# Two float32r parts for q and k, with two heads in the 64-row halves of TensorE's array

**Trace summary.** How to read it: one execution, slowest core, us unless ns; L and a number is a source line. 1 busy time by engine, 2 the same in 40 slices (tenths; PEclk the granted TensorE clock), 3 DMA queues, 4 the chain that set the end, 5 groups by cost and what they waited for, 6 DMA issues and landing times.

```text
span 1639.0 us, 21594 instructions
## 1 busy us (share of the span) xinstructions
PE 1425.7 (87%) x6624; PEld 502.0 (31%) x6624; DVE 1104.9 (67%) x1224; ACT 869.8 (53%) x1185; POOL 922.3 (56%) x728
## 2 busy tenths in 40 slices
PE   3789989899899989989898899989989998898884
PEld 1223323333233332323333233333323333232232
DVE  4666676866777676776867667676777768675422
ACT  2035556465555646456564545645555564555652
POOL 3046676665666556565655556655565656565741
PEclk8689999999999999999999899999999999998996
DMA  6665536254543525354362545425363451441120
GB/s 160 116 113 115 111 102 111 85 115 79 123 103 103 109 82 116 81 113 100 103 120 83 113 86 110 103 96 104 78 138 75 107 107 59 93 93 41 48 65 13
DMA packets 141656, 158.61 MB, mean 97 GB/s; under 512 B 26720, under 2 KB 104304, under 8 KB 141424
## 3 DMA queue, kind: packets, MB, share of 16 engines
q1 hardware_dynamic: 113088, 105.72, 33.6%
q10 hardware_dynamic: 28480, 51.65, 9.3%
HBM read 104.87 MB, written 35.65 MB: 86 GB/s over the span
## 4 chain that ended last, share of the span: by engine, by line
PE 49%; DMA 12%; DVE 12%; SPq 11%; issue 8%; ACT 5%; POOL 2%; ACTq 0%; DVEq 0%; POOLq 0%
PE ring L516 8%; PE ring L456 8%; PE ring L532 7%; PE att L546 7%; PE ring L501 7%; SPq L352 6%; DMA shift<-neg_max 6%; PE den L557 5%; PE ring L449 5%; DVE row_max L962 5%; SPq L321 4%; ACT probs L601 3%; DMA parts_k<-split 2%; PE ring L495 2%; DMA q_stack<-shift 2%
## 5 line engine op out<-in xcount | busy, mean ns | idle before, releaser
L800 POOL TENSOR_TENSOR pairs<-probs 128x512 f32<-128x512 f32 x512 | 668.2, 1312 | 566.2 <-ACT probs L601 565.7
L962 DVE TENSOR_REDUCE row_max<-ring 128x2 f32<-128x1024 f32 x512 | 620.6, 1217 | 203.6 <-PE ring L532 200.2
L601 ACT ACTIVATE probs<-ring 128x1024 f32<-128x1024 f32 x512 | 518.9, 1022 | 395.9 <-PE ring L516 390.9
L516 PE MATMUL ring<-q_stack,k_stack 100*128 100x512 bf16 x1024 | 316.5, 392 | 66.4 <-DMA q_stack<-shift 23.3
L532 PE MATMUL ring<-k_stack,q_stack 97*128 97x512 bf16 x1024 | 323.5, 400 | 43.4 <-ACT probs L601 16.6
L546 PE MATMUL att<-probs,values 128*32 128x512 f32 x2048 | 280.2, 620 | 5.3 <-ACT probs L601 5.3
L516 PEld LDWEIGHTS ring<-q_stack,k_stack 100*128 100x128 bf16 x1024 | 75.0, 98 | 387.7 <-issue 248.2
L532 PEld LDWEIGHTS ring<-k_stack,q_stack 97*128 97x128 bf16 x1024 | 93.1, 100 | 206.7 <-ACT probs L601 46.2
L557 PE MATMUL den<-pairs,pick 128*32 128x512 f32 x1024 | 147.5, 650 | 0.0
L501 PE MATMUL ring<-probs2T,values 128*128 128x512 f32 x256 | 118.3, 606 | 2.3 <-issue 2.3
L456 PE MATMUL ring<-w1v_sb,ctx_v 128*128 128x256 f32 x256 | 78.7, 475 | 38.4 <-DVE row_max L962 38.4
(11 more groups left out here) (77 smaller groups left out, 1304.5 us busy)
## 6 DMA issues: line engine op xcount, KB each, us to landing
q_stack<-parts_q SPq DMA_DIRECT2D x192, 128.0 KB, 4.2
k_stack<-parts_k SPq DMA_DIRECT2D x192, 128.0 KB, 6.8
xs<-x_dram ACTq DMA_DIRECT2D x32, 512.0 KB, 3.3
ctx_v<-ctx_dram ACTq DMA_DIRECT2D x32, 512.0 KB, 3.2
parts_q<-split SPq DMA_DIRECT2D x32, 384.0 KB, 3.1
parts_k<-split SPq DMA_DIRECT2D x32, 384.0 KB, 3.0
ctx_k<-ctx_dram ACTq DMA_DIRECT2D x16, 512.0 KB, 4.5
mean<-raw SPq DMA_DIRECT2D x256, 32.0 KB, 2.0
```

The costliest lines, as they stand in the source:

```text
L516: last = nc.tensor.matmul(ps[:, j, :], k_stack[p][0:ROWS, head, kb * P:kb * P + P], q_stack[p][0:ROWS, head, :], start=True, stop=True)
L601: nc.scalar.activation(probs[sub % 2][:, i, :, :], slot("st", b, t), ACT.Exp, scale=SCALE)\
L800: nc.gpsimd.tensor_tensor(out=pairs[sub % 2][:, i, :], in0=probs[sub % 2][:, i, 0, :], in1=probs[sub % 2][:, i, 1, :], op=ALU.add).then_in ...
L962: nc.vector.reduce_max(row_max[:, t // 16, 2 * (t % 16):2 * (t % 16) + 2], slot("mx", b + 1, t), axis=AX.X).then_inc(max_done.sem, 1)
```

**Starting point.**

- time, median of 3 runs: 1638.4 us (1635.53 to 1640.0)
- profiled execution: time, span: 1641.1 us, 1639.0 us
- TensorE matmul busy: 1425.7 us (87%)
- VectorE busy: 1104.9 us (67%)
- GpSimd busy: 922.3 us (56%)
- ScalarE busy: 869.8 us (53%)
- row maximum on VectorE, 128x1024, x512: 620.6 us, 1217 ns each
- exponential on ScalarE, 128x1024, x512: 518.9 us, 1022 ns each
- pair sums on GpSimd, 128x512, x512: 668.2 us, 1312 ns each
- chain that ended last: TensorE, DMA, VectorE, SyncE's queue: 49%, 12%, 12%, 11%

**Task.**

```python
# layer 0, per batch element
q, k, v = Wq @ x + bq, Wk @ ctx + bk, Wv @ ctx + bv        # [256, 512], split into 16 heads of 16 channels
attn = softmax(where(mask, (q / 4).T @ k, -inf))            # [16, 512, 512]
mean, ex2 = attn @ v, attn @ (v * v)
std = sqrt(relu(ex2 - mean * mean))
x1 = (masked_instance_norm(x, mask) * std + mean) * mask
# layer 1, per batch element
q, k, v = W1q @ x1 + b1q, W1k @ ctx + b1k, W1v @ ctx + b1v  # depth 32, 32, 256
out = v @ softmax(q.T @ k).T + x1
```

**Change tried.** q and k are split into two float32r parts. Three products of parts, the mask row and two shift rows make 51 rows per head, so that head h sits in rows 0 to 50 and head h + 8 in rows 64 to 114 of the same stack column. The two matmuls of a call are then two heads with the same block of keys (or queries), each on its own 64 rows; before, they were two blocks of one head on 100 rows (97 in `maxima`). The steps are reordered so that a group of four heads goes through the key blocks one after the other; GpSimd's pair sums become half as many of twice the size, and the attention matmuls of a first key block follow two steps after its exponentials start. The third part's operations on ScalarE and GpSimd, and the extra parts of the negated maximum on VectorE, are gone. The stack loads remain twelve transfers per half with the same bytes, in runs of 2 KB where they were 1 KB; the shift rows come in two transfers where there was one.

```diff
-PARTS = 3
-Q_PARTS = (0, 1, 0, 1, 0, 2)
-K_PARTS = (0, 0, 1, 1, 2, 0)
+PARTS = 2
+Q_PARTS = (0, 1, 0)
+K_PARTS = (0, 0, 1)
+STRIP = 64
...
-        split, rest = sb("split", [P, CH, PARTS, T], bf16), sb("rest", [P, T], fp32)
-        q_stack = [sb(f"q_stack{p}", [P, HEADS, T], bf16) for p in range(2)]
+        split = sb("split", [P, CH, PARTS, T], fp32r)
+        q_stack = [sb(f"q_stack{p}", [P, HALF, T], fp32r) for p in range(2)]
...
-                    for j, part in enumerate(order):
-                        src = parts_dram[n][p][part, half * P:half * P + P, :]
-                        sp.dma_start(stack[D * j:D * j + D, here, :], src.rearrange("(h d) t -> d h t", d=D))\
-                            .then_inc(stack_in[half].sem, 16)
+                    for a in range(2):
+                        for j, part in enumerate(order):
+                            row, ch = STRIP * a + D * j, P * a + P // 2 * half
+                            src = parts_dram[n][p][part, ch:ch + P // 2, :]
+                            sp.dma_start(stack[row:row + D, here, :].bitcast(fp32),
+                                         src.rearrange("(h d) t -> d h t", d=D)).then_inc(stack_in[half].sem, 16)
...
             def scores(b, p, t):
-                sub, i = divmod(t, GROUP)
-                head, kp = GROUP * (sub // 2) + i, sub % 2
+                g, kb, pair = t // 8, t // 2 % 4, t % 2
...
-                for j in range(2):
-                    kb = 2 * kp + j
-                    last = nc.tensor.matmul(ps[:, j, :], k_stack[p][0:ROWS, head, kb * P:kb * P + P],
-                                            q_stack[p][0:ROWS, head, :], start=True, stop=True)
+                for a in range(2):
+                    rows = slice(STRIP * a, STRIP * a + ROWS)
+                    last = nc.tensor.matmul(ps[:, a, :], k_stack[p][rows, PAIRS * g + pair, kb * P:kb * P + P],
+                                            q_stack[p][rows, PAIRS * g + pair, :], start=True, stop=True)
...
             def maxima(b, o, t):
-                for j in range(2):
-                    qb = 2 * qp + j
-                    last = nc.tensor.matmul(ps[:, j, :], q_stack[o][0:ROW_MAX, head, qb * P:qb * P + P],
-                                            k_stack[o][0:ROW_MAX, head, :], start=True, stop=True)
+                for a in range(2):
+                    rows = slice(STRIP * a, STRIP * a + ROW_MAX)
+                    last = nc.tensor.matmul(ps[:, a, :], q_stack[o][rows, h, qb * P:qb * P + P],
+                                            k_stack[o][rows, h, :], start=True, stop=True)
...
-                nc.gpsimd.tensor_tensor(out=pairs[sub % 2][:, i, :], in0=probs[sub % 2][:, i, 0, :],
-                                        in1=probs[sub % 2][:, i, 1, :], op=ALU.add).then_inc(pair_done.sem, 1)
+                here = slice(2 * pair, 2 * pair + 2)
+                nc.gpsimd.tensor_tensor(out=pairs[sub % 2][:, here, :], in0=probs[sub % 2][:, 0, here, :],
+                                        in1=probs[sub % 2][:, 1, here, :], op=ALU.add).then_inc(pair_done.sem, 1)
```

More of the change, by code:

```diff
@@ L44 @@
 ROWS = ROW_MAX + PARTS
+PAIRS = GROUP // 2
 SCALE = 1.0 / float(D) ** 0.5
 MASKED = 3.0e38
-TWO_BF16_ONES = 1.0 + 0x3F80 * 2.0 ** -23
 EPS = 1e-5
@@ L147, in build @@
 def build(nc, x_in, ctx_in, mask_in, wqT, bq, wkT, bk, wvT, bv, w1qT, b1q, w1kT, b1k, w1vT, b1v, out):
-    fp32, bf16, fp32r = mybir.dt.float32, mybir.dt.bfloat16, mybir.dt.float32r
+    fp32, fp32r = mybir.dt.float32, mybir.dt.float32r
     ALU, ACT, AX = mybir.AluOpType, mybir.ActivationFunctionType, mybir.AxisListType
-    parts_dram = [[nc.dram_tensor(f"parts_{n}{p}", (PARTS, C, T), bf16, kind="Internal").ap()
+    parts_dram = [[nc.dram_tensor(f"parts_{n}{p}", (PARTS, C, T), fp32, kind="Internal").ap()
                    for p in range(2)] for n in "qk"]
-    shift_dram = [[nc.dram_tensor(f"shift_{h}{p}", (PARTS, HALF * KB, P), bf16, kind="Internal").ap()
+    shift_dram = [[nc.dram_tensor(f"shift_{h}{p}", (PARTS, HALF * KB, P), fp32, kind="Internal").ap()
                    for p in range(2)] for h in range(2)]
@@ L157, in build @@
     inv_dram = nc.dram_tensor("inv_dram", (HEADS, T), fp32, kind="Internal").ap()
-    maskrow_dram = nc.dram_tensor("maskrow", (B, HEADS * T), bf16, kind="Internal").ap()
+    maskrow_dram = nc.dram_tensor("maskrow", (B, T), fp32, kind="Internal").ap()
     ctx = ExitStack()
@@ L192, in build @@
         ctx_v = sb("ctx_v", [P, CH, T], fp32)
-        split, rest = sb("split", [P, CH, PARTS, T], bf16), sb("rest", [P, T], fp32)
-        q_stack = [sb(f"q_stack{p}", [P, HEADS, T], bf16) for p in range(2)]
-        k_stack = [sb(f"k_stack{p}", [P, HEADS, T], bf16) for p in range(2)]
-        row_max = sb("row_max", [P, 2, HALF * KB], fp32)
-        neg_max, neg_rest = sb("neg_max", [32, PARTS, P], bf16), sb("neg_rest", [32, P], fp32)
+        split = sb("split", [P, CH, PARTS, T], fp32r)
+        q_stack = [sb(f"q_stack{p}", [P, HALF, T], fp32r) for p in range(2)]
+        k_stack = [sb(f"k_stack{p}", [P, HALF, T], fp32r) for p in range(2)]
+        row_max = sb("row_max", [P, 2, 2, HALF // 2 * KB], fp32)
+        neg_max = sb("neg_max", [32, PARTS, P], fp32r)
         values = [sb(f"values{p}", [P, KB, HEADS, 2 * D], fp32) for p in range(2)]
-        probs = [sb(f"probs{p}", [P, GROUP, 2, T], fp32) for p in range(2)]
+        probs = [sb(f"probs{p}", [P, 2, GROUP, T], fp32) for p in range(2)]
         pairs = [sb(f"pairs{p}", [P, GROUP, T], fp32) for p in range(2)]
@@ L224, in build @@
         pick_cleared = sem("pick_cleared")
-        ONES = SUBS // 2 + len(k_stack)
+        ONES = SUBS // 2 + 2 * len(k_stack)
+        CONSTS = 2 + 2 * len(q_stack)
         wq_in, wk_in, mask_u8_in = sem("wq_in"), sem("wk_in"), sem("mask_u8_in")
@@ L234, in build @@
         parts_out = [Tally(f"parts_out_{n}", 32) for n in "qk"]
-        stack_in = [Tally(f"stack_in{h}", 16 * 2 * len(Q_PARTS)) for h in range(2)]
-        maskrow_in = [Tally(f"maskrow_in{h}", 16) for h in range(2)]
+        stack_in = [Tally(f"stack_in{h}", 16 * 4 * len(Q_PARTS)) for h in range(2)]
+        maskrow_in = [Tally(f"maskrow_in{h}", 32) for h in range(2)]
         shift_out = [Tally(f"shift_out{h}", 16) for h in range(2)]
-        shift_in = [Tally(f"shift_in{h}", 16) for h in range(2)]
+        shift_in = [Tally(f"shift_in{h}", 32) for h in range(2)]
         moments_in = [Tally(f"moments_in{n}", 16 * HEADS) for n in range(2)]
@@ L249, in build @@
         rest_made = [Tally(f"rest_made_{n}", 2) for n in "qk"]
-        v_biased, shift_rest = Tally("v_biased", 1), Tally("shift_rest", 2)
+        v_biased = Tally("v_biased", 1)
         k2_made, v2_made, q2_made = Tally("k2_made", 1), Tally("v2_made", 2), Tally("q2_made", 1)
         exp2_done, probs2T_made, result_made = Tally("exp2_done", KB), Tally("probs2T_made", 2), Tally("result_made", 2)
+        part1 = [Tally(f"part1_{n}", 2) for n in "qk"]
+        neg1, neg2 = Tally("neg1", 2), Tally("neg2", 2)
         FREED = dict(st=(exp_done, 1), mx=(max_done, 1), q=(rest_made[0], 1), k=(rest_made[1], 1),
-                     v=(v_biased, 1), shift=(shift_rest, 1), k2=(k2_made, 1), v2=(v2_made, 1),
+                     v=(v_biased, 1), shift=(neg2, 1), k2=(k2_made, 1), v2=(v2_made, 1),
                      q2=(q2_made, 1), s2=(exp2_done, 2), t2=(probs2T_made, 1), o2=(result_made, 1))
[L257 to L261, removed]
+        v_squared, pair_done = Tally("v_squared", 2), Tally("pair_done", SUBS * PAIRS)
         att_copied, den_copied, inv_made = Tally("att_copied", 4), Tally("den_copied", 1), Tally("inv_made", 1)
@@ L332, in load_shift @@
                 sp.wait_ge(*shift_in[half].after(d, 0))
-                sp.dma_start(q_stack[p][ROW_MAX:ROWS, half * HALF:(half + 1) * HALF, :],
-                             shift_dram[half][p].rearrange("s (h q) i -> s h (q i)", q=KB))\
-                    .then_inc(shift_in[half].sem, 16)
+                for a in range(2):
+                    src = shift_dram[half][p][:, 16 * a:16 * a + 16, :]
+                    sp.dma_start(q_stack[p][STRIP * a + ROW_MAX:STRIP * a + ROWS, 4 * half:4 * half + 4, :].bitcast(fp32),
+                                 src.rearrange("s (h q) i -> s h (q i)", q=KB)).then_inc(shift_in[half].sem, 16)
             def store_parts(n, d, p):
                 for half in range(2):
-                    sp.wait_ge(*part3[n].after(d, half + 1))
+                    sp.wait_ge(*rest_made[n].after(d, half + 1))
                     sp.dma_start(parts_dram[n][p][:, half * P:half * P + P, :].rearrange("s p t -> p s t"),
-                                 split[:, half, :, :]).then_inc(parts_out[n].sem, 16)
+                                 split[:, half, :, :].bitcast(fp32)).then_inc(parts_out[n].sem, 16)
             def compact(d, g):
@@ L529, in maxima, with attend @@
                     pe.wait_ge(*maskrow_in[1].after(b + 2, 0))
-                for j in range(2):
```

(88 more changed lines are left out.)

55 lines of the change are left out of this document (19 added, 36 removed).

**Forecast.** TensorE was taken to bound the kernel, busy 1425.7 of 1639.0 us. The sum was 1638 - 205 (shorter calls) + 50 (VectorE and queue) = 1483, say 1485 us; range 1420 to 1570 us, faster given 0.86.

**After the run.** New time over old: 1.0309, so slower.

The changed kernel takes 1690.35 us (median of 4 runs, 1684.7 to 1693.8), against 1639.2 us before: ratio 1.0309, 95% interval 1.0273 to 1.0346. It is slower. The profiled execution took 1691.16 us, its span is 1689.4 us, and the mean granted clock of TensorE fell from 0.936 to 0.892.

What follows compares the result with a forecast made beforehand.

Steps and rivals of the forecast that it cites:

- The row halves overlap, and a call becomes shorter: Scores and maxima calls: two matmuls side by side, 0.43 to about 0.23 us; rival without overlap about 1780 us, slower 0.1.
- 0.2 us less per call, 205 us in all: Scores and maxima calls on TensorE: 0.2 us saved on each of 1024 calls, 205 us as the ceiling.
- the 440 us of the prediction: Scores and maxima calls on TensorE: 1024 calls at 0.43 us, about 440 us said to lie on the path.
- Only 50 us are given back, by VectorE and by the queue of transfers: VectorE waits and the once-per-batch-element store queue together: 50 us taken off the gain, called a guess.
- VectorE holds TensorE up more often: Three-place ring: VectorE's 1104.9 us come close to TensorE's remaining 1220, so each waits for the other more often.
- The queue of transfers sets a floor: Stores of moments, parts and row maxima through one queue: 29.3 us per batch element, not shrinking with the steps.

**Why the prediction was wrong.**

The forecast was 1485 us and faster; measured were 1690 us, 3.1% slower than before. Below, a call is the pair of score matmuls of two heads; a step has one call for the exponentials and one for the row maxima; steps come in groups of four, and TensorE's results go into a ring of three PSUM places, each of which has to be read before it is used again.

*The row halves overlap, and a call becomes shorter.* Right in kind. A call was followed by the next after 0.23 to 0.34 us instead of 0.43, and with both matmuls put on the same rows the kernel took 1921 us. The Trainium skill, "TensorE: Matmul & The Clock Gate", section "The mechanism" of its part on packing small matmuls, says that tiles in different row groups overlap; the trace agrees, with 0.34 us for a pair in two halves and mostly 0.57 us for a pair on the same rows.

*0.2 us less per call, 205 us in all.* Mis-sized. Per batch element the calls fell from 32.8 to 25.3 us, 7.5 us or 120 us in all, because only some calls are followed after 0.23 us, most after 0.33 or 0.34, and at half clock a call took 0.60 (832.25 to 832.85 us in the timeline of the changed kernel). Nor did all 1024 calls lie on the path, as the 440 us of the prediction had it: in the chain that ended last before the change their two lines have 8% and 7% of the span, some 246 us.

*Only 50 us are given back, by VectorE and by the queue of transfers.* This is the step that failed. The prediction gave the reordering of the steps no price, and the new places of the attention and denominators' blocks are the main cause of the outcome. The change moved the attention blocks from the first and second steps of each group of four to the second and fourth, and the denominators' from the fourth to the third, where nine of the seventeen other TensorE jobs of a batch element already stood, and left most first steps with nothing but the two short calls. TensorE's waits rose from 9.0 to 17.2 us per batch element, 131 us over sixteen, more than the calls gave. A third step holds TensorE longer (41.6 against 31.6 us in all eight of a batch element), and ScalarE stood for 8.30 us behind one of them, 5.29 us behind the same one before. In the first and second steps that follow, TensorE asks for a place of the ring that VectorE or ScalarE has not yet emptied: there its waits rose from 2.7 to 11.1 us. How the one leads to the other is read from the timeline; that the places of the blocks make the waits is what the runs show. With the attention and denominators' blocks alone put back into their old steps, and all else of the change kept, the waits were 10.1 us and the kernel took 1566.3 us, 124 us less than as changed and 4.2% less than before. With only the denominators moved out of the third step it took 1649.0 us; with both attention blocks late, but the first step empty and the third loaded as in the change, it took 1691.1 us, as if nothing had been done. Most of the rest of the way to 1485 us is the mis-sized gain of the calls: with the blocks in their old places they took 24.6 us per batch element, 131 us less over sixteen than before and not 205.

*Nothing was said of the clock.* The longer waits were followed by stretches at the half level of 1.2 GHz: after waits of 1.67 and 2.15 us, a denominators' block took 1.93 us instead of 1.06. By the mean granted clock, 0.936 before and 0.892 after, half-clock time rose from 210 to 365 us of the span, and TensorE's other work from 55.0 to 58.2 us per batch element, 51 us over sixteen.

*VectorE holds TensorE up more often.* Right, but for the most part through the new places: TensorE's waits that a VectorE operation ended came to 45 us between 400 and 1300 us before, 91 us after, and 29 us with the blocks back in their old steps. A small part came in a way not foreseen. Pair sums of 128x1024 on GpSimd stretched an operation of 128x2 on VectorE from 1.20 to 2.28 us. Its share is small: narrow sums in the changed kernel left the time at 1688 us, and wide sums in the kernel before cost 1.1%. What narrow sums give with the blocks in their old places was not measured.

*The queue of transfers sets a floor.* Not in the changed kernel, where that queue has 2% of the chain that ended last. It showed once the blocks were back in their old steps: the wait for the shift rows was then the longest of TensorE's, 34.5 us in 900.

**What to carry to other kernels.**

Where engines hand work on through a few shared places, what a faster instruction gives depends on how evenly the other work is spread over the steps: look at the length and the waits of each step of the period, not at an engine's total. A change that also reorders steps is two changes, and the order is to be priced against the table that placed everything else. When a kernel becomes slower although every engine is busy for less time, sum the waits by step before looking at single operations.

**What the runs showed of the hardware.**

With both matmuls of a call on the same 51 rows of the array, TensorE's waits were as few as before the change (9.0 us per batch element), and yet the mean granted clock was 0.83, lower than in any other run. Two falls to half clock there, at 648.80 and 764.85 us, followed no wait of 0.25 us or more. Before the second, TensorE ran transposes of layer 1 from 760.08 us and calls on 51 rows from 761.74 to 764.50; the granted clock was 1.00 from 761.70 to 764.80 us and 0.50 from 764.90 to 771.00. In the changed kernel, where the same calls run in pairs on two halves, the falls between 600 and 840 us all came after waits of 1.67 to 3.56 us. Why the clock fell without such waits when all calls ran on the same rows, and whether the transposes had a part in it, no run here isolates.
